# Splitting the keys first, and moving constant loads and the last head's next-key products to other engines

## What was changed

The keys of all four chunks are split ahead of most queries, two chunks at a time. Every step has a semaphore of its own in place of two shared counters. The loads of x are issued ahead of the table loads on SyncE's queue, the negative identity goes to ScalarE's queue with its own semaphore, and six other constants and the nineteen later ones go to GpSimd's queue. Head 0's keys are stacked first, and all of its stacking is on SyncE's queue. In head 14, which has 29 items to place between its 68 tiles instead of 35, the items keep the pace of the other heads. In the last head the two next-key products of each chunk are on VectorE instead of GpSimd.

```diff
-VALUES_AT = (2, 4, 6, 8)
+VALUES_AT = (2, 4, 8)
...
                     while at < len(items) and (n >= last_head_at(items[at]) if hd.h == NH - 1 else
-                                               at * TILES < (n + 1) * len(items)):
+                                               at * TILES < (n + 1) * (PAIRS + 1)):
                         pe_item(pe, hd, items[at], base + at, (even + at) % 2)
                         at += 1
                     pe_scores(pe, hd, n)
...
-                seq(nc.vector.tensor_tensor(den[:, sl], den[:, sl], nxt[:, sl], ALU.add), 2 * c + 1)
-                seq(nc.vector.reciprocal(den[:, sl], den[:, sl]), 2 * c + 2)
-                dve.wait_ge(added, c + 1)
+                nc.vector.tensor_tensor(v_nxt[:, sl], v_nxt[:, sl], nxt[:, sl], ALU.mult).then_inc(nxt_done, 1)
+                seq(nc.vector.tensor_tensor(den[:, sl], den[:, sl], nxt[:, sl], ALU.add), 3 * c + 1)
+                dve.wait_ge(nxt_done, c + 1)
+                seq(nc.vector.tensor_tensor(num[:, sl], num[:, sl], v_nxt[:, sl], ALU.add), 3 * c + 2)
+                seq(nc.vector.reciprocal(den[:, sl], den[:, sl]), 3 * c + 3)
                 nc.vector.tensor_tensor(num[:, sl], num[:, sl], den[:, sl], ALU.mult).then_inc(normed, 1)
...
-                        if hd.h == NH - 1 and (g, i) in ((1, 1), (1, 2), (1, 3), (1, 4)):
-                            pool_next(pool, i - 1)
-
-            def pool_next(pool, c):
-
-                sl = slice(c * BANK, (c + 1) * BANK)
-                pool.wait_ge(mx_read, item_base(NH - 1) + c + 3)
-                nc.gpsimd.tensor_tensor(v_nxt[:, sl], v_nxt[:, sl], nxt[:, sl], ALU.mult).then_inc(nxt_done, 1)
-                pool.wait_ge(nxt_done, c + 1)
-                pool.wait_ge(moved_all, 16 * MOVES)
-                nc.gpsimd.tensor_tensor(num[:, sl], num[:, sl], v_nxt[:, sl], ALU.add).then_inc(added, 1)
...
+            def wait_keys(eng):
+
+                for done in (k_high, k_whole, k_middle, k_low_set):
+                    eng.wait_ge(done, NC)
...
                 for c in range(NC):
                     sl = slice(c * BANK, (c + 1) * BANK)
                     sp.dma_start(xt[:, sl], x_cols[:, sl]).then_inc(x_in[c], 16)
-                    sp.dma_start(t_sin[:, sl], rot_sin[:, sl]).then_inc(tab_in[c], 16)
-                for dst, src in ((neg_b, neg_ident), (id_b, ident_b), (id_f, ident_f), (mk_low4, mask_low4),
-                                 (mk_up, mask_up), (of_head_sb, of_head), (of_parts_sb, of_parts)):
-                    sp.dma_start(dst[:], src).then_inc(consts, 16)
+                for c in range(NC):
+                    sl = slice(c * BANK, (c + 1) * BANK)
+                    sp.dma_start(t_cos[:, sl], rot_cos[:, sl]).then_inc(tab_in[c], 16)
                 sp.wait_ge(filled, 9)
 
-                sp.wait_ge(a_pro, a_at("q_mid", 1))
-                sp.wait_ge(d_pro, d_at("lo_q", 1))
+                wait_keys(sp)
+                stack_keys(sp, Head(0), first_keys)
+                wait_queries(sp, 2)
                 stack_queries(sp, Head(0), 0, S // 2, first_half)
-                sp.wait_ge(a_pro, a_at("r_mid", 1))
-                sp.wait_ge(d_pro, d_at("lo_r", 1))
+                wait_turned(sp, 2)
                 stack_turned(sp, Head(0), 0, S // 2, first_half)
-                sp.wait_ge(a_pro, a_at("k_lo", NC - 1))
-                stack_keys(sp, Head(0), first_keys)
-                sp.wait_ge(a_pro, A_ALL)
-                sp.wait_ge(d_pro, D_ALL)
+                wait_queries(sp, NC)
+                stack_queries(sp, Head(0), S // 2, S, other_half)
+                wait_turned(sp, NC)
                 stack_turned(sp, Head(0), S // 2, S, other_half)
                 stack_keys(sp, Head(1), stacked[1])
                 stack_queries(sp, Head(1), 0, S, stacked[1])
                 stack_turned(sp, Head(1), 0, S, stacked[1])
                 for i, dst in enumerate((q_scratch, r_scratch, k_scratch)):
                     sp.dma_start(dst, split[i][:]).then_inc(kept, 16)
-                for dst, src in ((bo[:], bo_col), (id_rw[:, 0:C], ident_f), (id_rw[:, C:], router_cols),
-                                 (wo_t[:, 0], w_o_t_most), (wo_t[:, 1], w_o_t_last),
-                                 (wo_most[:, 0:C], w_o_most), (wo_last[:, 0:C], w_o_last), (rb[:], router_bias),
-                                 (pick_last_sb[:], pick_last), (ids_sb[:], expert_ids), (steps_sb[:], steps),
-                                 (tri_sb[:], triangle), (numbers_sb[:], numbers), (before_sb[:], before),
-                                 (count_cols_sb[:], count_cols), (count_blocks_sb[:], count_blocks),
-                                 (ordinals_sb[:], ordinals), (pad_rows_sb[:], pad_rows), (row_col_sb[:], row_col)):
-                    sp.dma_start(dst, src).then_inc(later_in, 16)
...
+                def keys(c):
+
                     pe.wait_ge(x_in[c], 16)
                     if c >= 2:
-                        pe.wait_ge(a_pro, a_at("qu", c - 2))
-                        pe.wait_ge(d_pro, d_at("cos", c - 2))
-                    nc.tensor.matmul(mx_ps[c % 2][:, 0:BANK], w_sb[:, 0, :], cols,
+                        pe.wait_ge(k_low_set, c - 1)
+                    nc.tensor.matmul(s_ps[c % 2][:], w_sb[:, 2, :], xt[:, c * BANK:(c + 1) * BANK],
+                                     start=True, stop=True).then_inc(k_full, 1)
...
+                def take_high(c):
+
+                    pe.wait_ge(k_high, c + 1)
+                    pe.wait_ge(k_whole, c + 1)
+                    nc.tensor.matmul(s_ps[c % 2][:], neg_b[:], split[2][:, 0, c * BANK:(c + 1) * BANK],
+                                     start=False, stop=True, skip_group_check=True).then_inc(high_less, 1)
...
+                pe.wait_ge(w_in, 2 * 16)
+                keys(0)
+                keys(1)
+                queries(0)
+                pe.wait_ge(neg_in, 16)
+                take_high(0)
+                take_high(1)
+                swapped_queries(0)
+                take_middle(0)
+                take_middle(1)
+                queries(1)
+                keys(2)
+                keys(3)
+                swapped_queries(1)
+                take_high(2)
+                take_high(3)
+                queries(2)
+                take_middle(2)
+                take_middle(3)
+                swapped_queries(2)
+                queries(3)
+                swapped_queries(3)
...
                 pe.wait_ge(filled, 9)
+                wait_keys(pe)
+                values(0)
+                wait_queries(pe, NC)
+                pe.wait_ge(by_sin, NC)
+                pe.wait_ge(by_cos, NC)
                 pe.wait_ge(slot_consts, 9 * 16)
-                pe.wait_ge(a_pro, A_ALL)
-                pe.wait_ge(d_pro, d_at("cos", NC - 1))
+                pe.wait_ge(consts, 6 * 16)
                 for i, item in enumerate(FIRST_ITEMS):
                     if i in VALUES_AT:
...
                 act.dma_start(uv[:], uv_cols).then_inc(w_in, 16)
+                act.dma_start(neg_b[:], neg_ident).then_inc(neg_in, 16)
                 for c in range(NC):
                     sl = slice(c * BANK, (c + 1) * BANK)
-                    act.dma_start(t_cos[:, sl], rot_cos[:, sl]).then_inc(tab_in[c], 16)
+                    act.dma_start(t_sin[:, sl], rot_sin[:, sl]).then_inc(tab_in[c], 16)
...
+                def high_keys(c):
+
+                    act.wait_ge(k_full, c + 1)
+                    nc.scalar.activation(split[2][:, 0, cols(c)], s_ps[c % 2][:], ACT.Copy).then_inc(k_high, 1)
+                    nc.scalar.activation(kf[:, cols(c)], s_ps[c % 2][:], ACT.Copy).then_inc(k_whole, 1)
+
+                def middle_keys(c):
+
+                    act.wait_ge(high_less, c + 1)
+                    nc.scalar.activation(split[2][:, 1, cols(c)], s_ps[c % 2][:], ACT.Copy).then_inc(k_middle, 1)
+
+                def low_keys(c):
+
+                    act.wait_ge(middle_less, c + 1)
+                    nc.scalar.activation(split[2][:, 2, cols(c)], s_ps[c % 2][:], ACT.Copy).then_inc(k_low_set, 1)
...
+                high_keys(0)
+                high_keys(1)
+                high_queries(0)
+                middle_keys(0)
+                middle_keys(1)
+                low_keys(0)
+                low_keys(1)
+                middle_queries(0)
+                high_queries(1)
+                high_keys(2)
+                high_keys(3)
+                high_turned(0)
+                middle_keys(2)
+                middle_keys(3)
+                low_keys(2)
+                low_keys(3)
+                middle_turned(0)
+                middle_queries(1)
+                high_turned(1)
+                high_queries(2)
+                middle_turned(1)
+                middle_queries(2)
+                high_turned(2)
+                high_queries(3)
+                middle_turned(2)
+                middle_queries(3)
+                high_turned(3)
+                middle_turned(3)
...
```

(169 more changed lines are left out.)

## The computation

```python
S, C, H, dk = 2048, 128, 16, 8
Q, K, V = heads(x @ Wq), heads(x @ Wk), heads(x @ Wv)
term1 = einsum('bhqd,bhkd->bhqk', Q, K)
term2 = einsum('bhqd,kd->bhqk', Q, r)            # r: sines and cosines of the distance
term3 = einsum('hd,bhkd->bhk', u, K)[:, :, None, :]
term4 = einsum('hd,kd->hk', v, r)[None, :, None, :]
scores = (term1 + term3 + rel_shift(term2 + term4)) / sqrt(dk)
x = layernorm(x + (softmax(scores) @ V).merge() @ Wo + bo)
logits = x @ router_w.T + router_b
gates, idx = top2(logits)                         # 8 experts, F = 512
x = layernorm(x + sum_e gate_e * (silu(x @ gate_w[e].T) * (x @ up_w[e].T)) @ down_w[e].T)
```

## The kernel as it stood

| quantity | value |
|---|---|
| median of three runs | 1169.89 us |
| profiled execution, time | 1168.95 us |
| profiled execution, span | 1167.2 us |
| TensorE matmul busy | 1031.4 us (88%) |
| VectorE busy | 793.2 us (68%) |
| ScalarE busy | 692.6 us (59%) |
| GpSimd busy | 217.2 us (19%) |
| first maximum product of head 0 | 51.55 us |
| first row of maxima of head 0 copied out | 117.20 us |
| same copy for head 15 | 899.44 us |

### Its profile

The page is one execution under the profiler, slowest core; times in us unless marked ns, Lnnn a source line. Parts: engine busy times, 40 slices in busy tenths (PEclk is TensorE's granted clock), DMA queues, the critical chain, the costliest instruction groups (busy, mean ns, idle before and its releaser), DMA issues. The chain is left out here.

```text
span 1167.2 us, 19326 instructions
## 1 busy us (share of the span) xinstructions
PE 1031.4 (88%) x6818; PEld 438.4 (38%) x6818; DVE 793.2 (68%) x1041; ACT 692.6 (59%) x1325; POOL 217.2 (19%) x446
## 2 busy tenths in 40 slices
PE   4485999999999999999999999999998881899990
PEld 1253333333333333333333333333333231465650
DVE  4375878787777878877877878777775347322325
ACT  4311467677676767777676767767676754233342
POOL 2100011111111111111111111111111420455540
PEclk8576799999999999999999999999999985799995
DMA  6361102011020201102010101102020006011113
GB/s 188 43 176 41 42 3 50 21 33 47 5 52 1 52 3 50 34 19 52 1 52 2 51 22 31 46 7 52 2 65 9 5 1 252 26 40 39 41 32 110
DMA packets 25799, 52.53 MB, mean 45 GB/s; under 512 B 10318, under 2 KB 13694, under 8 KB 24810
## 3 DMA queue, kind: packets, MB, share of 16 engines
q1 hardware_dynamic: 21434, 43.06, 13.7%
q0 software_dynamic: 3120, 6.74, 2.0%
q10 hardware_dynamic: 1152, 1.51, 0.5%
HBM read 35.30 MB, written 12.98 MB: 41 GB/s over the span
## 5 line engine op out<-in xcount | busy, mean ns | idle before, releaser
L502 ACT ACTIVATE probs<-s_ps 128x512 f32<-128x512 f32 x1088 | 584.1, 601 | 261.9 <-PE s_ps L339 144.3
L429 DVE TENSOR_REDUCE red<-mx_ps 128x1 f32<-128x1024 f32 x512 | 601.8, 1220 | 172.9 <-PE mx_ps L266 116.6
L366 PE MATMUL pv_ps<-probs,v_head 128*32 128x512 f32 x2048 | 275.3, 610 | 1.5 <-POOL probs L526 1.5
L266 PE MATMUL mx_ps<-k_up,q_up 111*128 111x512 bf16 (+3 forms) x640 | 195.0, 360 | 14.8 <-DMA k_up<-split 13.9
L526 POOL TENSOR_SCALAR_AFFINE_SELECT probs<-probs 128x128 f32<-128x128 f32 x256 | 74.7, 292 | 641.4 <-ACT probs L502 640.2
L339 PE MATMUL s_ps<-q_up,k_up 114*128 114x512 bf16 (+3 forms) x640 | 192.3, 351 | 1.7 <-ACT probs L502 1.0
L263 PE MATMUL mx_ps<-k_low,q_low 96*128 96x512 bf16 (+2 forms) x576 | 166.2, 352 | 11.5 <-DVE red L429 11.3
L342 PE MATMUL s_ps<-q_low,k_low 99*128 99x512 bf16 (+3 forms) x576 | 174.5, 348 | 1.6 <-ACT probs L502 1.3
L263 PEld LDWEIGHTS mx_ps<-k_low,q_low 96*128 96x128 bf16 x576 | 51.0, 99 | 122.8 <-issue 61.8
L339 PEld LDWEIGHTS s_ps<-q_up,k_up 114*128 114x128 bf16 x640 | 61.1, 98 | 94.5 <-ACT probs L502 45.1
L342 PEld LDWEIGHTS s_ps<-q_low,k_low 99*128 99x128 bf16 x576 | 55.5, 98 | 82.4 <-ACT probs L502 46.2
(11 more groups left out here) (194 smaller groups left out, 727.1 us busy)
## 6 DMA issues: line engine op xcount, KB each, us to landing
o_scratch<-o_head SPq DMA_DIRECT2D x13, 256.0 KB, 3.1
wg<-gate_cols SPq DMA_DIRECT2D x1, 2048.0 KB, 8.0
wu<-up_cols SPq DMA_DIRECT2D x1, 2048.0 KB, 12.5
wd<-down_cols SPq DMA_DIRECT2D x1, 2048.0 KB, 9.5
back<-y_rows SPq DMA_DIRECT2D x4, 512.0 KB, 5.3
q_scratch<-split SPq DMA_DIRECT2D x1, 1536.0 KB, 6.2
r_scratch<-split SPq DMA_DIRECT2D x1, 1536.0 KB, 9.2
k_scratch<-split SPq DMA_DIRECT2D x1, 1536.0 KB, 13.4
```

The lines of the kernel that those rows point to most:

```text
L266: last = nc.tensor.matmul(bank[:, o + left:o + BANK], q_up[s][0:UP_MAX_ROWS, t * P:(t + 1) * P], k_up[s][0:UP_MAX_ROWS, k0 + left:k0 + BAN ...
L366: last = nc.tensor.matmul(bank[32 * c:32 * c + 32, :], v_head[s][:, kb, :], src, start=(kb == 0), stop=True, skip_group_check=True)
L429: nc.vector.reduce_max(red[:, s, j // 2, j % 2:j % 2 + 1], bank[:, :], AX.X).then_inc(mx_read, 1)
L502: nc.scalar.activation(probs[:, n % PER_GROUP], score_bank(hd, n)[:], ACT.Exp, scale=SCALE).then_inc(s_read, 1)
```

## Timing with the edit

The edit saved 2.3% of the run time.

The kernel takes 1143.06 us after the change (1142.55 to 1143.24) against 1169.42 us before; the ratio is 0.9774 with a 95% interval of 0.9757 to 0.9791. The profiled executions have spans of 1167.2 and 1141.3 us, 25.9 us apart.

| stretch | before, us | after, us | difference |
|---|---|---|---|
| start to head 0's first maximum product | 51.55 | 39.53 | -12.02 |
| from there to the copy of head 0's maxima | 65.65 | 56.54 | -9.11 |
| from there to the copy of head 14's result, early in head 15 | 791.10 | 791.52 | +0.42 |
| from there to the transpose of the last head's result | 53.43 | 48.39 | -5.04 |
| from there to the end | 205.47 | 205.32 | -0.15 |

The account below looks back on a forecast made before the run. The prediction took the heads, run one after the other, to set the end, with three stretches on that path. Gains of 6.5 + 10 + 3.5 + 3 = 23 us, tail unchanged, gave 1146 us, range 1137 to 1155 us.

Parts of the forecast that it names:

- The wait for the constants in the first stage: First stage: TensorE's 6.31 us wait for constants goes once the negative identity is loaded early; splitting ends about 6 us sooner.
- The gain of the first stage: Head 0's first maximum product starts at 44 to 46 us instead of 51.55, a gain of 6 to 7 us.
- The later loads: Among head 0's maxima: nineteen later constants, issued earlier on GpSimd's queue, end VectorE's idle time; about 10 us gained.
- The maximum of head 15: End of head 14: an earlier maximum ends TensorE's 2.35 us wait and ScalarE running dry; some 3 to 4 us gained.
- The last head: Last head: VectorE in place of GpSimd ends TensorE's waits of 1.90 and 1.09 us; some 3 us gained.
- The way to a slower time: 25 added loads hold up GpSimd's queue, masks and next-key scores come late, stacking takes back the rest: 1174 us; slower, chance 0.03.

## Review

### Why the prediction was right

It said 1146 us, between 1137 and 1155, and the kernel took 1143.06 us against 1169.42. The measured outcome comes from three stretches: of the 25.9 us by which the profiled span fell, 12.02 lie ahead of head 0's first maximum product, 9.11 between it and the copy of head 0's maxima, and 5.04 in the last head. The sum had 6.5 + 10 + 3.5 + 3 = 23 us for them; that it came within 3 us is partly luck, because two terms that were too small (the first stage by 5.5 us, the last head by 2 us) and one that was not there at all (3.5 us for an earlier maximum of head 15) went against each other.

The wait for the constants in the first stage was read rightly. TensorE had waited 6.31 us for constants of which it needed one. With the negative identity alone loaded early and waited for by itself, the first maximum started 6.87 us earlier and the kernel took 1160.75 us against 1168.67.

The gain of the first stage was mis-sized: 6 to 7 us were put down, and 12.02 came. The prediction let the stacking of keys and queries, eighteen issues on one queue, take back nearly all that the new order gives. In fact, the last conversion ends 5.8 us earlier (34.73 us against 40.49), and the distance from it to the first maximum shrinks by another 6.3 us, from 11.06 to 4.80. The earlier end is the early identity's: with it alone the last conversion ended at 33.54 us. The shorter distance has two parts. With the early identity and the second half's queries taken off ScalarE's queue, the distance was 8.15 us, against 11.14 us with the early identity alone: the two queues had slowed each other, and the keys' six issues fell from 9.01 to 6.99 us. With the keys stacked behind the first half's queries in the changed kernel, on one queue, it was 8.00 us against 4.80: stacked first, the keys go out under the remaining conversions, from 20.96 us instead of 38.47. The eighteen issues then follow each other until 37.92 us, so the queue sets the start of the maxima, as the prediction had it; what it had too late is when that row of issues begins. The Trainium skill says in "DMA: Bandwidth & Descriptors", section "Issuing engines are not separate DMA queues", that transfers started by different engines interleave on the same 16 DMA engines, and that starting them from several engines saves only the time of initiating them. The trace agrees that little is saved: from the keys' first issue to the end of the last of the second half's queries it took 15.52 us with two queues at work and 15.94 us with one. It shows besides that the issues themselves can grow, with 9.01 us for the keys' six beside the second queue and 6.99 us without.

What the new order of splitting adds to the early identity and the single queue is small on record. With those two alone and the old order, the first maximum came at 40.13 us, against 39.53 after the whole change; the 0.60 us between them are less than the 1.57 us by which the keys' first issue differed between two runs before anything in which they differ could act. In these two traces the new order's conversions end later (34.73 us against 31.98), which takes back most of what stacking the keys first gives. No run tried the new order by itself.

The later loads were read rightly. TensorE and VectorE had waited some 10 us among head 0's maxima for nineteen loads at the end of SyncE's queue, and the sum had 10 us for it. With these loads alone moved to GpSimd's queue, the stretch from the first maximum to the copy of the maxima took 56.53 us instead of 65.65, 9.12 us less, and 56.54 us in the kernel after. Once the wait is gone, VectorE's reductions bound most of the stretch, but not all of it as the prediction had it: in the kernel after, VectorE is idle for 6.13 us in one piece, up to 68.79 us, while TensorE works on the next-key scores.

The maximum of head 15 was the step that failed: 3 to 4 us were put down for having it sooner. With head 14's items at the pace of the other heads, and nothing else changed, its copy came at 894.15 us instead of 899.44 and the kernel took 1169.54 us against 1168.67, no gain within the interval (0.9991 to 1.0023). The wait of 2.35 us was not a wait that an earlier start ends. The product that follows the last reduction waits for VectorE's chain of seven small steps (897.68 to 899.11 us before) wherever it stands, and TensorE took none of the products behind it first; the wait measured 2.35 us before, 2.35 us with the pace alone and 2.34 us after. The clock's fall goes with it: the granted clock stood at 0.50 behind the wait in all three, from 900.2 to 906.7, from 894.9 to 897.9 and from 874.0 to 877.0 us. Nor do the tiles around it gain: with the new pace the copy of head 13's result came 51.81 to 51.83 us after that of head 12 in three traces, instead of 51.25 us in the five with the old pace, and the copy of head 14's result 52.12 to 52.36 us later, which lies within the 51.99 to 52.85 us of the old pace.

The last head was under-sized: 3 us for the two waits of 1.90 and 1.09 us on GpSimd, and 5.04 us measured. The rest goes with TensorE's clock, which the prediction left out. Between 930.9 and 933.9 us of the kernel before, TensorE was busy for 1.12 us of 3.00; then its granted clock stood at 0.56 and 0.50, half of 2.4 GHz, until 941 us. With the two products alone on VectorE the clock stayed at 1.00 over that stretch and the last head took 48.56 us instead of 53.43 (48.39 after the whole change), while the runs that kept them on GpSimd kept waits of 1.89 to 1.92 us, with products of 1.93 to 1.94 us behind them where 1.06 us is usual. The waits and the fall of the clock went together, and no run separates them.

The way to a slower time that the prediction named, GpSimd's queue held up by 25 added loads, did not come: the last of them was issued at 26.8 us and GpSimd's next-key product began at 34.91 us, right behind the last conversion, as it had before.

### What to carry to other kernels

A wait that stands in a row is worth its own length only if nothing else on the same queue or engine then ends the same stretch: with all stacking on a single queue the first maximum came 4.5 us earlier and the kernel gained nothing, because loads at the end of that queue still came last and the wait for them rose from 10.34 to 13.06 us. So put each load on the queue by when it is needed, and wait for it where it is used. Before counting a wait of an engine that takes its work in order, as TensorE did here, as gained by earlier work, ask whether what it waits for starts earlier against the instruction that waits; if both move together, as with the maximum of the last head, nothing is gained.

### What was not expected of the hardware

One idle spell of about 2 us in TensorE's otherwise full work was followed by some 7 us at half the clock (granted 0.56 and 0.50), so that 3 us of waits cost 5.0 us. Behind the wait of 2.35 us for head 15's maximum it stood at 0.50 for 6.5 us, and in the kernel after still for 3 us. With two queues stacking at the same time an issue of the keys took up to 2.29 us; with one, and nothing else changed, the same six took 0.71 to 1.92 us (in the kernel after, on one queue but beside loads on GpSimd's, 0.69 to 2.21 us). And with the later loads alone on GpSimd's queue the five times fell into two groups, 1156.3 to 1158.1 and 1163.5 us; the profiled execution, of the second group, had a pair of f32 products that took 1.90 us in its first stage where the kernel before had 1.02 us, with a first maximum 2.98 us later. What sets that was not settled.
